# A ViT tower's token attention: scores summed per quarter of the tokens, turned in 32x32 blocks by VectorE, keys formed from gathered pixels

## Chip, cores and metric

One core of one Trainium2 chip runs the whole program in one launch. The metric is the device time of that core in microseconds (us), the median of repeated runs. Lower is better.

## What is computed

The input is 128 images of 64 channels and 64x64 pixels. Stage one makes tokens of it, stage two is a mixture of experts. Cut to what the change touches:

```
x = features.reshape(b, c, h, 4, w, 4)                 # 16 pixels under each token
reduce_feats = x.mean((3, 5))
q  = ln(reduce_feats) @ Wq.T                           # one query per token
kv = ln(unf) @ Wkv.T                                   # keys, values for the 16 pixels
attn  = softmax(einsum('bhpd,bhpnd->bhpn', q * scale, k))    # over the 16 pixels
aggre = einsum('bhpn,bhpnd->bhpd', attn, v)
h = reduce_feats + aggre @ proj_w.T + proj_b
h = layernorm(h + lightning_attention(h))              # chunks of 128 tokens, causal, decayed
h = layernorm(h + moe(h))                              # top 2 of 8 experts
```

All of stage one is in fp32.

## The kernel before

The work of stage one is cut into 128 units. A unit is 128 tokens of two images; the two images' 64 channels fill the 128 partitions. A unit has 2048 pixels per partition, handled as four passes `j` of 512. Each engine runs its own hand-written order, four units (`r` = 0 to 3) to a loop body; semaphores tie the engines together. PE's order is unrolled, the others loop. Because the stages of a unit are spread over several steps, one step of an engine holds the score sums of unit u-1, the weighted sum of values of unit u-2, the query and key projections of the chunk attention of unit u-3, its scores of unit u-4, and so on. Odd `r` (s = 1) has a few more instructions than even `r`.

One step, by the names and lines of before:

- PE, in this order: `selected` (L355, L359) multiplies the products query times key (`kqs`) and the centred squares (`sqs`) by 0/1 selection matrices, which sums them per head into PSUM bank B7, four matmuls of 512 columns each, with the partitions of B7 split in four groups of 32 rows; `scores` (L472) of the chunk attention into banks 0 to 3; `attn_qk` (L446, L447) into B6; `turned` (L370), four 128x128 transposes of the copied sums `ssb` into bank 4 (`SB`); `attn_vk` (L457), which overwrites parts of B6 and B7; then `keys(0)` (L389, L394), `queries` (L431), `values(0)` (L416), chunk attention (L491) around `keys(1)`, `keys(2)`, `aggregated` (L507), `values(1)`, `queries_turned` (L440), `keys(3)`, and three small ones (L512, L520, L527).
- `keys(j)` forms keys into bank 0 and centred pixels into bank 1. Those two banks are also `QB[0]` and `QB[1]` of `scores`, so `keys(0)` waits for the first `mask`.
- ScalarE: `gather(2)` (L597) collects every fourth pixel of `xb` into `xd`; then the copy of B7 to `ssb` (L606), `gather(3)`, then `qT` and `kT` (L615, L616), for which `attn_vk` on PE waits; two squares (L572), copies of `attn_vk`'s result (L626 to L634), `centred(0)` (L579), the rsqrt chain (L648 to L651), `centred(1)`, and so on.
- VectorE: `mask(0)`, `mask(1)` (L883) on the chunk scores; `keys(0)` (L872: keys times query into `kqs`); the reduction `agg` (L894) over what GpSimd has multiplied; `keys(1)`; small ones; `keys(2)`; softmax; `keys(3)`; `aw` (L939), and so on.
- GpSimd: values times weights `pv` (L711, four of 512), which wait for `aw`; two halving adds (L718), for which `agg` waits; then work for other units.

So there is a ring over the engines: `keys(3)` on PE, `kqs` and `aw` on VectorE, `pv` on GpSimd, `agg` and then `kqs` of `keys(1)` on VectorE, and the last part of the chunk attention with `keys(2)`, `values(1)` and `keys(3)` on PE. The other ring stays mostly on PE: `keys(3)`, `selected`, `scores`, `attn_qk`, `attn_vk`, `keys(0)`, `keys(1)`.

Of the kernel before, what the change touches and what calls it, by code (L numbers as in the profile page):

```python
# [13 lines left out]
def vit_tower_kernel(nc, x, ln_q_w, ln_q_b, Wq, ln_kv_w, ln_kv_b, Wkv, proj_w, proj_b,  # L14
                     w_qkv, w_proj, b_proj, slopes, router_w, w1, b1, w2, b2, out):
    P = 128
    B, C, HH, WW = x.shape
    ST = 4
# [64 lines left out]
    with ExitStack() as ctx:  # L83
# [52 lines left out]
        with ExitStack() as early:  # L136
            def sb1(name, shape, dt=F32):
                return early.enter_context(nc.sbuf_tensor(name, shape, dt))
# [25 lines left out]
            sqs = sb1("sqs", [P, ST, PX // ST])  # L164
            ssb = sb1("ssb", [P, PX // ST])
            pv = sb1("pv", [P, N * P])
# [47 lines left out]
            sel_pe = sem("sel_pe")  # L214
            sev_done = sem("sev_done")
            tr_pe = sem("tr_pe")
            rs_ch = sem("rs_ch")
# [45 lines left out]
            xr = x.rearrange("(i q n) c (s a b) w -> q s b i (n c) a w", q=2, n=2, s=2, b=ST)  # L263
            NL = ST
            NV = 2
            NM = 2

            def heads(ap):
                return ap.rearrange("p (m c) -> p m c", c=C)

            def row(ap, n):
# [55 lines left out]
            def _(pe):  # L327
# [16 lines left out]
                def step(i, r):  # L344
# [4 lines left out]
                    def selected():  # L349

                        if there(i, r, 1):
                            pe.wait_ge(kq_done, done(i, r, 1, ST))
                            pe.wait_ge(qq_done, done(i, r, 0, 1))
                            for b in range(ST):
                                nc.tensor.matmul(B7[b * TG:(b + 1) * TG, :], selk[:], kqs[:, b, :], start=True,  # L355
                                                 stop=False)
                            pe.wait_ge(cs_done, done(i, r, 1, ST))
                            for b in range(ST):
                                mm = nc.tensor.matmul(B7[b * TG:(b + 1) * TG, :], selv[:], sqs[:, b, :],  # L359
                                                      start=False, stop=True)  # L360
                            mm.then_inc(sel_pe, 1)

                    def turned():

                        if there(i, r, 1):
                            pe.wait_ge(sev_done, done(i, r, 1, 1))
                            pe.wait_ge(den_done, done(i, r, 2, 1))
                            sv = ssb[:].rearrange("p (t d) -> p d t", d=ST)
                            for d in range(ST):
                                mm = nc.tensor.transpose(SB[:, d * P:(d + 1) * P], sv[:, d, :], ident[:])  # L370
                            mm.then_inc(tr_pe, 1)

                    def keys_free(j):

                        if there(i, r, 0):
                            if j == 0:
                                pe.wait_ge(x_in[r], 16 * NL * (i + 1))
                                pe.wait_ge(mask_done, done(i, r, 4, NM, 1 - NM))
                            pe.wait_ge(kq_done, done(i, r, 1, ST, j))
                            pe.wait_ge(cs_done, done(i, r, 1, ST, j))  # L380

                    def keys(j):

                        if not there(i, r, 0):
                            return
                        xv = xb[:, r, :].rearrange("p (b q) -> p b q", b=ST)
                        for m in range(2):
                            own = slice(m * C, (m + 1) * C)
                            nc.tensor.matmul(KB[own, :],  # L389
                                             w_ckv[own, 2 * P + m * C:2 * P + (m + 1) * C], xv[own, j],  # L390
                                             start=True, stop=True)
                        for m in range(2):
                            own = slice(m * C, (m + 1) * C)
                            mm = nc.tensor.matmul(CB[(1 - m) * C:(2 - m) * C, :],  # L394
                                                  w_ckv[own, m * C:(m + 1) * C], xv[own, j],
                                                  start=True, stop=True)
                        mm.then_inc(kc_pe, 1)

                    def values_free(v):

                        if there(i, r, 0):
                            pe.wait_ge(mask_done, done(i, r, 4, NM))
                            pe.wait_ge(vs_done, done(i, r, 1, NV, v))
                            pe.wait_ge(xd_done, done(i, r, 1, ST, 2 * v + 2))

# [16 lines left out]
                    def queries():  # L422

                        if there(i, r, -1):
                            pe.wait_ge(xs_done, done(i, r, -1, 1))
                            pe.wait_ge(vk_ev, done(i, r, 3, 2))
                            if s == 1:
                                pe.wait_ge(st_ev, pairs(i, r, 0, 2))
                            for m in range(2):
                                own = slice(m * C, (m + 1) * C)  # L430
                                mm = nc.tensor.matmul(B67[:, m, 0:P + HEADS], h1[own, 4 * i + r + 1, 0:P], w_qc[own, :],  # L431
                                                      start=True, stop=True)
                            mm.then_inc(qp_pe, 1)
# [16 lines left out]
                    def attn_vk():  # L450

                        if there(i, r, 3):
                            pe.wait_ge(qk_ev, done(i, r, 3, 2))
                            pe.wait_ge(sev_done, done(i, r, 1, 1))
# [77 lines left out]
                    attn_qk()  # L532
                    turned()
                    keys_free(0)
# [21 lines left out]
            def _(act):  # L556
# [9 lines left out]
                def step(i, r):  # L566
# [22 lines left out]

                    def gather(j, ahead):  # L590

                        if there(i, r, -ahead):
                            f = (r + ahead) % 4
                            if j == 0:
                                act.wait_ge(x_in[f], 16 * NL * (i + 1 + (r + ahead) // 4))
                            act.wait_ge(v_pe, done(i, r, 1 - ahead, NV, j // 2 + 1 - NV))
                            nc.scalar.activation(  # L597
                                xd[:, j, :].rearrange("p (b t) -> p b t", b=ST),
                                xb[:, f, :].rearrange("p (b t d) -> p d b t", b=ST, d=ST)[:, j],
                                ACT.Copy).then_inc(xd_done, 1)  # L600

                    gather(2, 0)
                    if there(i, r, 1):
                        act.wait_ge(sel_pe, done(i, r, 1, 1))
                        act.wait_ge(tr_pe, done(i, r, 2, 1))
                        nc.scalar.activation(ssb[:], B7, ACT.Copy).then_inc(sev_done, 1)  # L606
                    gather(3, 0)
                    if there(i, r, 3):
# [8 lines left out]
                    if there(i, r, 5):  # L617

                        act.wait_ge(lt_done, done(i, r, 5, 1))
                        for m in range(2):  # L620
                            ins = squares(LT[:, m * CR:m * CR + C], ssq[:, m:m + 1], l2[:, m * C:(m + 1) * C])
                        ins.then_inc(ln_sq, 1)
                    if there(i, r, 3):
                        act.wait_ge(vk_pe, done(i, r, 3, 1))
# [17 lines left out]
                    link, n = chain(act, rs_ch, (4 * i + r + 2) * 4)  # L642
                    act.wait_ge(tr_pe, done(i, r, 1, 1))
                    act.wait_ge(den_done, done(i, r, 2, 1))
# [5 lines left out]
                    link(nc.scalar.activation(y0[:], lnv[:], ACT.Exp, scale=-0.5))  # L650
                    nc.scalar.activation(y0s[:], y0[:], ACT.Square).then_inc(rs_ch, 1)  # L651
                    centred(1)
                    values(0)
# [123 lines left out]
            def _(dve):  # L777
# [83 lines left out]
                def step(i, r):  # L861
# [15 lines left out]
                    def mask(f):  # L877

                        if there(i, r, 4):
                            if f == 0:  # L880
# [541 lines left out]
```

## Time and profile before

| | us |
|---|---|
| median of 3 runs | 2465.64 (2463.54 to 2467.04) |
| the profiled execution's own time | 2467.91 |
| its span, first to last instruction | 2466.0 |
| busy in the span: PE, VectorE, ScalarE, GpSimd | 2225.0, 1830.5, 1844.4, 1883.8 |

Stage one takes from about 58 us to about 2040 us, stage two the rest. All engines are busy for most of stage one, so the shares alone don't say which of them sets the pace. The granted clock in the middle of stage one is 1.00, which is the 2.4 GHz level.

### The profile page before, as it was taken

To read this page: it belongs to the slowest core of one execution; us is meant where nothing else is said; L and a number is where in the kernel's file an instruction comes from. 1 tells how busy PE (TensorE), PEld (TensorE's weight loads), DVE (VectorE), ACT (ScalarE), POOL (GpSimd) and SP (SyncE) were. 2 spreads that over 40 slices of the span, in tenths; PEclk is the share of its full clock that TensorE was granted. 3 is DMA by queue.
4 is the path that set the end of the run, shared out by engine and by line. 5 is a ranking of instruction groups with operands and counts; after the bars stand their busy time and mean duration, and the time that the engine had idled before them with its cause. 6 is when DMAs were issued, how large, how long until landed. Compare 5 with 4: busy or idle time off the path is not lost. (4 is left out here: it accounts for less than half of the span.)

```text
span 2466.0 us, 90547 instructions
## 1 busy us (share of the span) xinstructions
PE 2225.0 (90%) x32433; PEld 1025.5 (42%) x32433; DVE 1830.5 (74%) x4000; ACT 1844.4 (75%) x4405; POOL 1883.8 (76%) x2077
## 2 busy tenths in 40 slices
PE   1799999999999999999999999999999976999997
PEld 0344444444444444444444444444444442332222
DVE  4577777777777777777777777777777766777775
ACT  1888888888888888888888888888888854555554
POOL 2788889888889989888898888888888951333333
PEclk9999999999999999999999999999999987999999
DMA  4333333333333333333333333333333200110001
GB/s 83 71 71 70 70 71 73 72 73 72 72 73 71 70 70 70 70 70 70 70 70 70 70 70 70 70 70 70 71 73 73 47 2 1 24 23 21 20 22 28
DMA packets 573782, 147.91 MB, mean 60 GB/s; under 512 B 573504, under 2 KB 573504, under 8 KB 573504
## 3 DMA queue, kind: packets, MB, share of 16 engines
q1 hardware_dynamic: 573504, 143.53, 29.1%
q8 instruction: 256, 4.19, 0.7%
q14 instruction: 22, 0.18, 0.0%
HBM read 135.10 MB, written 8.39 MB: 58 GB/s over the span
## 5 line engine op out<-in xcount | busy, mean ns | idle before, releaser
L711 POOL TENSOR_TENSOR pv<-vs,aw 128x512 f32<-128x512 f32 x512 | 535.7, 1079 | 172.5 <-DVE aw L939 172.5
L597 ACT ACTIVATE xd<-xb 128x512 f32<-128x512 f32 x512 | 589.2, 1186 | 0.0
L389 PE MATMUL ps<-xb,w_ckv 64*64 64x512 f32 x2048 | 551.4, 615 | 5.4 <-DVE kqs L872 4.3
L394 PE MATMUL ps<-xb,w_ckv 64*64 64x512 f32 x2048 | 551.4, 615 | 0.0
L872 DVE TENSOR_TENSOR kqs<-ps,qqT 128x512 f32<-128x512 f32 x512 | 353.8, 691 | 231.1 <-PE ps L394 221.3
L579 ACT ACTIVATE sqs<-ps 128x512 f32<-128x512 f32 x512 | 308.5, 603 | 239.7 <-PE ps L394 239.5
L883 DVE TENSOR_TENSOR sm<-ps,decay 128x1024 f32<-128x1024 f32 x256 | 301.5, 1219 | 149.8 <-PE ps L472 149.8
L765 POOL TENSOR_TENSOR xt<-xb 128x512 f32<-128x512 f32 x256 | 326.2, 1275 | 23.2 <-issue 22.7
L718 POOL TENSOR_TENSOR pv<-pv 128x512 f32<-128x512 f32 x256 | 320.3, 1273 | 0.0
L416 PE MATMUL ps<-w_ckv,xd 64*64 64x64 f32 x16384 | 297.8, 221 | 0.0
L416 PEld LDWEIGHTS ps<-w_ckv,xd 64*64 64x64 f32 x16384 | 262.9, 135 | 33.9 <-issue 1.8
L894 DVE TENSOR_REDUCE agg<-pv 128x128 f32<-128x1024 f32 x128 | 253.5, 1981 | 24.4 <-POOL pv L718 18.9
L586 ACT ACTIVATE vs<-ps 128x1024 f32<-128x1024 f32 x256 | 261.9, 1023 | 0.5 <-PE ps L416 0.5
L1241 ACT ACTIVATE hid<-ps,b1p 128x1024 f32<-128x1024 f32 x128 | 142.7, 1115 | 131.8 <-PE ps L1154 131.7
L1358 DVE TENSOR_TENSOR hid<-ps,hid 128x512 f32<-128x512 f32 x256 | 162.9, 685 | 87.3 <-PE ps L1166 77.7
L491 PE MATMUL ps<-sm,vpad 128*32 128x128 f32 x4096 | 192.0, 284 | 34.6 <-DVE kqs L872 30.4
L768 POOL TENSOR_TENSOR xt<-xt 128x512 f32<-128x512 f32 x128 | 163.9, 1281 | 10.0
L491 PEld LDWEIGHTS ps<-sm,vpad 128*32 128x32 f32 x4096 | 90.6, 109 | 179.7 <-issue 106.8
L1086 POOL TENSOR_TENSOR outb<-y,yrs 128x512 f32<-128x512 f32 x32 | 33.4, 1043 | 154.3 <-DVE yrs L1378 154.3
L472 PE MATMUL ps<-qm,kT 32*128 32x512 f32 x1024 | 148.8, 651 | 0.0
L457 PE MATMUL ps<-w_av,hT 64*128 64x200 f32 x512 | 78.4, 376 | 77.1 <-ACT kT L616 76.7
L355 PE MATMUL ps<-kqs,selk 128*32 128x512 f32 x1024 | 136.4, 605 | 11.7 <-DVE kqs L872 2.7
(227 smaller groups left out, 4145.5 us busy)
## 6 DMA issues: line engine op xcount, KB each, us to landing
xb<-in_x_dram SPq DMA_DIRECT2D x512, 256.0 KB, 4.3
out_dram<-outb SPq DMA_DIRECT2D x128, 64.0 KB, 1.6
w1p<-in_L_ffn_w_dram SPq DMA_DIRECT2D x16, 16.0 KB
w2p<-in_L_ffn_w_dram SPq DMA_DIRECT2D x8, 16.0 KB
b1p<-in_L_ffn_b_dram SPq DMA_DIRECT2D x8, 0.2 KB
b2v<-in_L_ffn_b_dram SPq DMA_DIRECT2D x8, 2.0 KB
sm<-in_L_tok_Wkv_dram SPq DMA_DIRECT2D x4, 16.0 KB, 2.0
w_av<-in_L_attn_w_qkv_dram SPq DMA_DIRECT2D x4, 16.0 KB, 2.1
```

Source lines behind the costliest of these rows:

```text
L389: nc.tensor.matmul(KB[own, :], w_ckv[own, 2 * P + m * C:2 * P + (m + 1) * C], xv[own, j], start=True, stop=True)
L394: mm = nc.tensor.matmul(CB[(1 - m) * C:(2 - m) * C, :], w_ckv[own, m * C:(m + 1) * C], xv[own, j], start=True, stop=True)
L416: mm = nc.tensor.matmul(VB[m][h * C:(h + 1) * C, n * C:(n + 1) * C], xv[own, d, b, h * C:(h + 1) * C], w_ckv[own, P + m * C:P + (m + 1) * ...
L491: mm = nc.tensor.matmul(B5[g * W:(g + 1) * W, 0:P], vpad[:, s, at:at + W], sm[:, (4 * g + jj) * P:(4 * g + jj + 1) * P], start=(jj == 0), ...
L579: nc.scalar.activation(sqs[:, j, :], CB, ACT.Square).then_inc(cs_done, 1)
L586: nc.scalar.activation(vs[:, s, v * 8 * P:(v + 1) * 8 * P].rearrange("p (n m c) -> p m n c", m=2, c=C), ps[:, 2:4, :].rearrange("p m (n c) ...
L597: nc.scalar.activation(xd[:, j, :].rearrange("p (b t) -> p b t", b=ST), xb[:, f, :].rearrange("p (b t d) -> p d b t", b=ST, d=ST)[:, j], A ...
L711: nc.gpsimd.tensor_tensor(pv[:, at].rearrange("p (k d) -> p k d", d=D), vs[:, s, at].rearrange("p (k d) -> p k d", d=D), aw[:, j * W4:(j + ...
L718: nc.gpsimd.tensor_tensor(pv[:, j * 4 * P:(j + 1) * 4 * P], pv[:, j * 4 * P:(j + 1) * 4 * P], pv[:, (j + 2) * 4 * P:(j + 3) * 4 * P], ALU. ...
L765: ins = nc.gpsimd.tensor_tensor(xt[:, h * H:(h + 1) * H], xb[:, f, h * H:(h + 1) * H], xb[:, f, (h + 2) * H:(h + 3) * H], ALU.add)
L872: V.tensor_tensor(kqs[:, j, :].rearrange("p (t d) -> p t d", d=ST), KB.rearrange("p (t d) -> p t d", d=ST), qqT[:, s, :].unsqueeze(2).to_b ...
L883: V.tensor_tensor(sm[:, f * 1024:(f + 1) * 1024].rearrange("p (h c) -> p h c", c=P), ps[:, 2 * f:2 * f + 2, :].rearrange("p g (h c) -> p ( ...
```

## The change

`selected` now takes the columns of `kqs` and `sqs` in another split: its four matmuls each take a quarter of the tokens (32) with all 16 pixels, where they took a pass of four image rows. Each 32x32 block of B7 then holds 32 score columns (16 of them keys' heads) against 32 tokens, so one block transpose of VectorE, B7 into `SB`, gives the layout that the softmax wants. The copy to `ssb` and PE's four transposes are gone. For the order of columns to fit, the keys are formed from `xd` (the gathered pixels) and no longer from `xb`, and VectorE's product `kqs` runs over [pass row, token] with the query repeated per row. ScalarE's `gather(3)` is split in two halves that stand later in its order. `attn_vk` and `queries` wait for the block transpose (`turn_done`).

```diff
@@ PE @@
-                            for b in range(ST):
-                                nc.tensor.matmul(B7[b * TG:(b + 1) * TG, :], selk[:], kqs[:, b, :], start=True,
-                                                 stop=False)
+                            for g in range(P // TG):
+                                nc.tensor.matmul(quarter(B7[g * TG:(g + 1) * TG, :]), selk[:], of_quarter(kqs, g),
+                                                 start=True, stop=False)
...
-                    def turned():
-
-                        if there(i, r, 1):
-                            pe.wait_ge(sev_done, done(i, r, 1, 1))
-                            pe.wait_ge(den_done, done(i, r, 2, 1))
-                            sv = ssb[:].rearrange("p (t d) -> p d t", d=ST)
-                            for d in range(ST):
-                                mm = nc.tensor.transpose(SB[:, d * P:(d + 1) * P], sv[:, d, :], ident[:])
-                            mm.then_inc(tr_pe, 1)
...
                             if j == 0:
-                                pe.wait_ge(x_in[r], 16 * NL * (i + 1))
                                 pe.wait_ge(mask_done, done(i, r, 4, NM, 1 - NM))
+                            pe.wait_ge(xd_done, done(i, r, 1, XP, j + 1 if j < ST - 1 else XP))
...
-                                             w_ckv[own, 2 * P + m * C:2 * P + (m + 1) * C], xv[own, j],
+                                             w_ckv[own, 2 * P + m * C:2 * P + (m + 1) * C], xd[own, j, :],
...
+                            pe.wait_ge(turn_done, done(i, r, 1, 1))        # queries, attn_vk
@@ ScalarE @@
                     gather(2, 0)
-                    if there(i, r, 1):
-                        act.wait_ge(sel_pe, done(i, r, 1, 1))
-                        act.wait_ge(tr_pe, done(i, r, 2, 1))
-                        nc.scalar.activation(ssb[:], B7, ACT.Copy).then_inc(sev_done, 1)
-                    gather(3, 0)
                     if there(i, r, 3):
...
                         ins.then_inc(ln_sq, 1)
+                    gather(3, 0, 0, ST // 2)
                     if there(i, r, 3):
...
                     nc.scalar.activation(y0s[:], y0[:], ACT.Square).then_inc(rs_ch, 1)
+                    gather(3, 0, ST // 2, ST)
                     centred(1)
@@ VectorE @@
-                            V.tensor_tensor(kqs[:, j, :].rearrange("p (t d) -> p t d", d=ST),
-                                            KB.rearrange("p (t d) -> p t d", d=ST),
-                                            qqT[:, s, :].unsqueeze(2).to_broadcast([P, P, ST]),
+                            V.tensor_tensor(kqs[:, j, :].rearrange("p (b t) -> p b t", b=ST),
+                                            KB.rearrange("p (b t) -> p b t", b=ST),
+                                            qqT[:, s, :].unsqueeze(1).to_broadcast([P, ST, P]),
                                             ALU.mult).then_inc(kq_done, 1)
...
+                    if there(i, r, 1):
+                        dve.wait_ge(sel_pe, done(i, r, 1, 1))
+                        V.transpose(SB, B7).then_inc(turn_done, 1)
                     mask(0)
                     mask(1)
                     keys(0)
```

On ScalarE, from the first gather of an odd step to its `centred(0)`, the order before is this (`xd` is a gather, `ssb` the copy, `l,ssq` the squares):

```order
L597 ACTIVATE xd<-xb 128x512 x2
L606 ACTIVATE ssb<-ps 128x512
L597 ACTIVATE xd<-xb 128x512
L615 ACTIVATE qT<-ps 128x128
L616 ACTIVATE kT<-ps 128x128
L572 ACTIVATE l,ssq<-ps 128x64 x2
L626 ACTIVATE vpad<-ps 128x16x8
```

The same place in the changed kernel:

```order
L591 ACTIVATE xd<-xb 128x512 [waits v_pe] x2
L604 ACTIVATE qT<-ps 128x128 [waits o_done,qd_done,qm_done,sc_done]
L605 ACTIVATE kT<-ps 128x128
L566 ACTIVATE l,ssq<-ps 128x64 [waits lt_done]
L566 ACTIVATE l,ssq<-ps 128x64
L591 ACTIVATE xd<-xb 128x256 [waits v_pe]
L616 ACTIVATE vpad<-ps 128x16x8 [waits lt_done,vk_pe]
```

The copy and a whole gather no longer stand before `qT`; half a gather stands before `vpad`, and the other half behind the rsqrt chain. On VectorE, at the turn from one step to the next, the changed kernel has one row more, the block transpose, ahead of the masks (`sm`):

```order
L958 TENSOR_TENSOR ps<-ps,htok 128x144
L880 STREAM_TRANSPOSE ps<-ps 128x512 [waits sel_pe]
L873 REGISTER_ALU [waits o_done]
L874 TENSOR_TENSOR sm<-ps,decay 128x1024 [waits sc_done]
L873 REGISTER_ALU
L874 TENSOR_TENSOR sm<-ps,decay 128x1024 [waits sc_done]
```

Every other VectorE row keeps its place; PE loses the row L370 between L447 and L457 and keeps the rest.

## Rows read from the trace of the kernel before

**Rows 1.** The page: PE in the span; who waited for whom (total, times, longest):
```profile
PE 2225.0 (90%) x32433; PEld 1025.5 (42%) x32433; DVE 1830.5 (74%) x4000; ACT 1844.4 (75%) x4405; POOL 1883.8 (76%) x2077
...
PE ps L457 <- ACT kT L616: 76.7, 126, 0.9
```

**Rows 2.** Timeline of PE, two units: start, duration, work, [idle before]:
```profile
1009.39 1.06 PE L355 MATMUL ps<-kqs,selk 128*32 128x512 f32 x8
...
1024.89 1.06 PE L355 MATMUL ps<-kqs,selk 128*32 128x512 f32 x8
1025.77 1.04 PE L359 MATMUL ps<-sqs,selv 128*32 128x512 f32 x8
1026.74 1.14 PE L472 MATMUL ps<-qm,kT 32*128 32x512 f32 x8
...
1028.14 0.39 PE L447 MATMUL ps<-hT,w_ak 128*128 128x128 f32 x2
1028.36 0.64 PE L370 MATMUL ps<-ident,ssb 128*128 128x128 f32 x4
1029.59 0.61 PE L457 MATMUL ps<-w_av,hT 64*128 64x200 f32 x4 [0.58 <-ACT kT L616]
...
1033.52 0.59 PE L394 MATMUL ps<-xb,w_ckv 64*64 64x512 f32 x2
...
1039.83 1.06 PE L355 MATMUL ps<-kqs,selk 128*32 128x512 f32 x8
```

**Rows 3.** Timeline of ScalarE in the second of these units:
```profile
1025.23 2.23 ACT L597 ACTIVATE xd<-xb 128x512 f32<-128x512 f32 x2
1027.33 0.62 ACT L606 ACTIVATE ssb<-ps 128x512 f32<-128x512 f32 x1
1027.80 1.20 ACT L597 ACTIVATE xd<-xb 128x512 f32<-128x512 f32 x1
1028.87 0.30 ACT L615 ACTIVATE qT<-ps 128x128 f32<-128x128 f32 x1
1029.03 0.31 ACT L616 ACTIVATE kT<-ps 128x128 f32<-128x128 f32 x1
...
1034.18 0.60 ACT L579 ACTIVATE sqs<-ps 128x512 f32<-128x512 f32 x1 [0.75 <-PE ps L394]
```

**Rows 4.** Timeline of VectorE: the masks of two units:
```profile
1027.94 2.36 DVE L883 TENSOR_TENSOR sm<-ps,decay 128x1024 f32<-128x1024 f32 x2 [1.30 <-PE ps L472]
...
1042.89 2.35 DVE L883 TENSOR_TENSOR sm<-ps,decay 128x1024 f32<-128x1024 f32 x2 [0.91 <-PE ps L472]
```

**Rows 5.** Timeline of VectorE: the reduction and `keys(1)` in three units:
```profile
1016.64 2.00 DVE L894 TENSOR_REDUCE agg<-pv 128x128 f32<-128x1024 f32 x1
1018.84 0.69 DVE L872 TENSOR_TENSOR kqs<-ps,qqT 128x512 f32<-128x512 f32 x1 [0.20 <-PE ps L394]
...
1032.32 1.96 DVE L894 TENSOR_REDUCE agg<-pv 128x128 f32<-128x1024 f32 x1 [0.19 <-POOL pv L718]
1034.21 0.67 DVE L872 TENSOR_TENSOR kqs<-ps,qqT 128x512 f32<-128x512 f32 x1
...
1062.59 1.98 DVE L894 TENSOR_REDUCE agg<-pv 128x128 f32<-128x1024 f32 x1 [0.16 <-POOL pv L718]
1064.64 0.69 DVE L872 TENSOR_TENSOR kqs<-ps,qqT 128x512 f32<-128x512 f32 x1
```

**Rows 6.** GpSimd: its adds in the timeline, and its multiplications on the page:
```profile
1029.70 2.50 POOL L718 TENSOR_TENSOR pv<-pv 128x512 f32<-128x512 f32 x2
...
L711 POOL TENSOR_TENSOR pv<-vs,aw 128x512 f32<-128x512 f32 x512 | 535.7, 1079 | 172.5 <-DVE aw L939 172.5
```

**Rows 7.** Groups by shape, 1000 to 1600 us: busy, mean ns | idle before:
```profile
L370 PE MATMUL ps<-ident,ssb 128*128 128x128 f32 x156 | 25.0, 282 | 0.0
...
L440 PE MATMUL ps<-ident,q 128*128 128x128 f32 x39 | 12.8, 328 | 0.0
```

**Rows 8.** Timeline of PE, the second unit of the program:
```profile
71.44 0.75 PE L370 MATMUL ps<-ident,ssb 128*128 128x128 f32 x4 [1.01 <-ACT ssb L606]
```

More of the change, by code:

```diff
@@ L164, in vit_tower_kernel @@
             sqs = sb1("sqs", [P, ST, PX // ST])
-            ssb = sb1("ssb", [P, PX // ST])
             pv = sb1("pv", [P, N * P])
@@ L214, in vit_tower_kernel @@
             sel_pe = sem("sel_pe")
-            sev_done = sem("sev_done")
-            tr_pe = sem("tr_pe")
+            turn_done = sem("turn_done")
             rs_ch = sem("rs_ch")
@@ L264, in vit_tower_kernel @@
             NL = ST
+            XP = ST + 1
             NV = 2
@@ L269, in heads, with quarter, of_quarter @@
                 return ap.rearrange("p (m c) -> p m c", c=C)
+            def quarter(ap):
+                return ap.rearrange("p (n t) -> p n t", t=P // 4)
+            def of_quarter(t, g):
+                return t[:].rearrange("p d (b t) -> p (d b) t", t=P)[:, :, g * P // 4:(g + 1) * P // 4]
             def row(ap, n):
@@ L353, in selected @@
                             pe.wait_ge(qq_done, done(i, r, 0, 1))
-                            for b in range(ST):
-                                nc.tensor.matmul(B7[b * TG:(b + 1) * TG, :], selk[:], kqs[:, b, :], start=True,
-                                                 stop=False)
+                            for g in range(P // TG):
+                                nc.tensor.matmul(quarter(B7[g * TG:(g + 1) * TG, :]), selk[:], of_quarter(kqs, g),
+                                                 start=True, stop=False)
                             pe.wait_ge(cs_done, done(i, r, 1, ST))
-                            for b in range(ST):
-                                mm = nc.tensor.matmul(B7[b * TG:(b + 1) * TG, :], selv[:], sqs[:, b, :],
+                            for g in range(P // TG):
+                                mm = nc.tensor.matmul(quarter(B7[g * TG:(g + 1) * TG, :]), selv[:], of_quarter(sqs, g),
                                                       start=False, stop=True)
                             mm.then_inc(sel_pe, 1)
-                    def turned():
-                        if there(i, r, 1):
-                            pe.wait_ge(sev_done, done(i, r, 1, 1))
-                            pe.wait_ge(den_done, done(i, r, 2, 1))
-                            sv = ssb[:].rearrange("p (t d) -> p d t", d=ST)
-                            for d in range(ST):
-                                mm = nc.tensor.transpose(SB[:, d * P:(d + 1) * P], sv[:, d, :], ident[:])
-                            mm.then_inc(tr_pe, 1)
                     def keys_free(j):
@@ L385, in keys @@
                             return
-                        xv = xb[:, r, :].rearrange("p (b q) -> p b q", b=ST)
                         for m in range(2):
@@ L394, in keys @@
                             mm = nc.tensor.matmul(CB[(1 - m) * C:(2 - m) * C, :],
-                                                  w_ckv[own, m * C:(m + 1) * C], xv[own, j],
+                                                  w_ckv[own, m * C:(m + 1) * C], xd[own, j, :],
                                                   start=True, stop=True)
@@ L403, in values_free @@
                             pe.wait_ge(vs_done, done(i, r, 1, NV, v))
-                            pe.wait_ge(xd_done, done(i, r, 1, ST, 2 * v + 2))
+                            pe.wait_ge(xd_done, done(i, r, 1, XP, 2 if v == 0 else XP))
                     def values(v):
@@ L453, in attn_vk @@
                             pe.wait_ge(qk_ev, done(i, r, 3, 2))
-                            pe.wait_ge(sev_done, done(i, r, 1, 1))
+                            pe.wait_ge(turn_done, done(i, r, 1, 1))
                             for m in range(2):
@@ L532, in step @@
                     attn_qk()
-                    turned()
                     keys_free(0)
@@ L588, in values, with gather @@
                                 ps[:, 2:4, :].rearrange("p m (n c) -> p m n c", c=C), ACT.Copy).then_inc(vs_done, 1)
-                    def gather(j, ahead):
+                    def gather(j, ahead, b0=0, b1=ST):
                         if there(i, r, -ahead):
@@ L597, in gather @@
                             nc.scalar.activation(
-                                xd[:, j, :].rearrange("p (b t) -> p b t", b=ST),
-                                xb[:, f, :].rearrange("p (b t d) -> p d b t", b=ST, d=ST)[:, j],
+                                xd[:, j, :].rearrange("p (b t) -> p b t", b=ST)[:, b0:b1],
+                                xb[:, f, :].rearrange("p (b t d) -> p d b t", b=ST, d=ST)[:, j, b0:b1],
                                 ACT.Copy).then_inc(xd_done, 1)
                     gather(2, 0)
-                    if there(i, r, 1):
-                        act.wait_ge(sel_pe, done(i, r, 1, 1))
-                        act.wait_ge(tr_pe, done(i, r, 2, 1))
-                        nc.scalar.activation(ssb[:], B7, ACT.Copy).then_inc(sev_done, 1)
-                    gather(3, 0)
                     if there(i, r, 3):
@@ L642, in step @@
                     link, n = chain(act, rs_ch, (4 * i + r + 2) * 4)
-                    act.wait_ge(tr_pe, done(i, r, 1, 1))
+                    act.wait_ge(turn_done, done(i, r, 1, 1))
                     act.wait_ge(den_done, done(i, r, 2, 1))
```

## The prediction, made before the changed kernel ran

> **What bounds the kernel now.** The first view is the page with the busy shares [rows 1]. PE is busy 90% of the span, but that only says where to look. The second is the chain of waits, in which one line of PE has a wait in 126 of 128 units: `attn_vk` (L457) waits for ScalarE's `kT`, 76.7 us in all, 0.61 us each. The third is the timeline, and it shows why [rows 2, 3]. ScalarE goes from two gathers (1025.23) through the copy `ssb` and a third gather to `qT` at 1028.87 with no idle time between, although the matmul that `qT` reads (L447) had ended at 1028.14 + 0.39 = 1028.53. So `kT` is late because ScalarE is busy with other things, and the four transposes L370 lie inside that wait: they take no time of their own on the path. A unit starts at L355, and two units take 1039.83 - 1009.39 = 30.44 us [rows 2], 15.22 us each.
>
> The fourth view is VectorE around the reduction `agg` [rows 5], and it shows a second bound. In the unit of 1032.32 `agg` had waited for GpSimd, whose adds end at 1029.70 + 2.50 = 1032.20 [rows 6], and `kqs` of `keys(1)` starts at 1034.21 right at `agg`'s end (1034.28, records overlap by 0.07). PE's `keys(1)` ended at 1033.52 + 0.59 = 1034.11, and PE then waits for that `kqs`. GpSimd's multiplications in turn wait for VectorE's `aw`, 172.5 us in all [rows 6], and `aw` comes from PE's `keys(3)`. That is a closed ring over PE, VectorE and GpSimd, in which the change touches nothing. The two rings run nearly level, and whichever is longer in a unit sets it.
>
> **The change, part by part.**
>
> *PE's four transposes go.* 0.28 us each by the group [rows 7], 128 x 4 x 0.282 = 144 us of busy time; overlapped they take 1028.36 to 1029.00 of a unit. On the path they are worth nothing while `kT` comes at 1029.34 (1029.03 + 0.31).
>
> *`ssb` and a whole gather go from before `qT`.* ScalarE's two gathers end at 1027.46, so `qT` then waits for L447 alone and starts by about 1028.57 where it started at 1028.87: `kT` comes 0.30 us earlier. PE's L457 started 0.25 us behind `kT`'s end, so it could start at 1029.29.
>
> *What is late next: `mask(0)`.* `attn_vk` stands behind the wait of `keys(0)` for the first mask. The two masks start at 1027.94 and take 2.36 us together [rows 4]; the first is done after about 1.22, at 1029.16. The way from VectorE to PE is 0.05 us at the least and 0.25 at the most, as with `kT`: L457 at 1029.21 to 1029.41. With the `kT` path as the other limit, L457 comes 0.18 to 0.30 us earlier than 1029.59. I take 0.24.
>
> *The block transpose on VectorE.* The trace has no such instruction. It waits for L359, which ends at 1025.77 + 1.04 = 1026.81, and the masks can't start before L472 has ended at 1027.88. VectorE sits idle before the masks for 1.30 us in the even units and 0.91 in the tightest odd ones [rows 4]. So the room is between 0.91 and 1.07 us. The nearest rows of 512 columns out of PSUM take 0.69 us [rows 5]; from there the price per column is (1.22 - 0.69)/512 = 1.04 ns. Below this it can't go for 512 columns by any row here. Upwards, two passes over the data would be 0.69 + 0.53 = 1.22 us, four passes 2.28 us. I take 0.70, the price of the row that is nearest in shape and in where it reads: it fits into the idle time and costs nothing. Its cover is thin: past 0.9 to 1.07 us each further 0.1 us moves the masks, and with them L457, by 0.1.
>
> The Trainium skill's page "Vector Engine (DVE) Microarchitecture Reference", section 3.8, says that the 32x32 array is pipelined to one element per cycle and lane; the rows' 1.04 ns per column is such a pace, but no row here shows a transpose. The page "VectorE: DVE Perf Modes", section "The three transpose paths", gives 311 ns for 128x128 in bf16; four such shapes behind one start-up would be an estimate of about 0.8 us, still inside the room, and the sum would be the same.
>
> *`selected` in strided columns.* The moving operand now comes in runs of 32 columns. The L370 transposes read every fourth element of `ssb` and took 282 ns, the contiguous L440 328 ns [rows 7]: steps in the moving operand cost nothing that shows. Lower bound 0; upper bound, if short runs cost as much as a second pass over one of the two groups, 0.9 us per unit. I take 0.
>
> *Keys from `xd`.* Same shapes and counts on PE. They wait for gathers: passes 0 to 2 are gathered before the step's `qT`, 3 us or more ahead. Pass 3 is whole only once the second half is done, ahead of `sqs` of `keys(1)`, some 2 us before `values(1)` and `keys(3)` want it. `kqs` with the query repeated per row reads 512 columns as before: 0.69 us.
>
> *`gather(3)` in halves.* A 512-column copy takes 0.62 and a 128-column one 0.30 us [rows 3], so about 0.19 is start-up; a strided half is 0.19 + (1.20 - 0.19)/2 = 0.70 us, both together 0.2 more than the whole. The first half stands before `vpad`, where ScalarE waits for the end of L457: that was 1029.59 + 0.61 = 1030.20, is 1029.96 at my gain, and the two squares behind `kT` leave room from about 1029.3, so the half ends at about 1030.0: level with it. The second stands where ScalarE sat idle 0.75 us before `sqs` [rows 3]: it fits too. If it ran over by 0.05 nothing would follow, since `kqs` (0.69) ends behind `sqs` (0.60) and PE waits for both. Without that cover it would cost its excess in every unit.
>
> *The sum.* PE's own ring gains 0.24 us in a unit as far as `keys(1)`. There it meets `agg`. Taking the 0.07 us overlap as the earliest start, `kqs` could start earlier by 1018.84 - 1018.57 = 0.27 us in the odd unit, by 0 in the even unit of 1034.21 and by 1064.64 - 1064.50 = 0.14 in the next even one [rows 5]; the pattern repeats every four units, two of them odd. Gains: 0.24, 0, 0.24, 0.14, so 0.62 in four, 0.155 per unit. With the bounds 0.18 and 0.27 in place of 0.24 it is 0.125 to 0.17. Full units run for some 1890 us, 124 of them: 19 us (15.5 to 21). At the start, before `agg` exists, PE waits 1.01 us for `ssb` and then turns for 0.7 [rows 8]: 1.7 us gained once. In all 21 us. The profiled execution would go from 2467.9 to about 2447. It lay 2.3 us above the median of the runs, so the forecast there is 2465.6 - 20.6 = 2445.
>
> **The rivals.**
>
> *A. Slower, through the block transpose.* If it takes longer than 1.07 us, masks, `attn_vk`, `keys(0)` and all behind them slip in each unit. The gain of 0.24 us is eaten at about 1.25 to 1.35 us; from there it is slower. Two passes (1.22) give about zero, four passes (2.28) put the masks 1.2 to 1.35 us late, net 1.0 per unit, 124 us: 2590. For it: no row shows the operation, and it reads and writes PSUM. Against it: the VectorE rows out of PSUM keep to about one column per 1.04 ns, whatever they compute [rows 4, 5]. Chance 0.12.
>
> *B. No change.* The GpSimd ring already sets every unit, and what PE gains is given back before `keys(1)`'s `kqs`. For it: one unit in four has no slack. Against it: the odd units show `kqs` waiting 0.20 us for PE's L394 and not for `agg` [rows 5]. It would also come about if the half gathers or the strided sums cost 0.15 us in a unit. Time 2461 to 2470. Chance 0.13.
>
> *C. Much faster.* PE is the bound by its busy share, and the 0.5 to 0.6 us of transposes that overlap leaves in each unit come out of the time, or the wait behind them as well: 0.6 x 124 = 75 us, 2390. Against it: `kT` can't come before L447, 0.76 us ahead of where L457 would start, and the `agg` ring has at most 0.27. Chance 0.05.
>
> *D. The `agg` ring is all that is left,* PE's gain being larger than I take: 0.27, 0, 0.27, 0.14 is 0.17 per unit, and should the even units gain their small overlap as well, 0.2: 2465.6 - 27 = 2439. Chance 0.10, below my own case.
>
> **How the numbers follow.** My case (2440 to 2455) has 0.60. The likeliest time is 2445. The range reaches from D's end, 2438, up into B, 2462; left out are A, C and a part of B. For this kernel 0.2%, 5 us, is about what a measurement can tell from no change. Faster by more: my case, C and D, 0.75. Within: B and the two-pass part of A, 0.13. Slower: the rest of A and a dearer `selected`, 0.12.
>
> **What the changed profile would show.** L370's row is gone and L457 starts about 0.75 us behind the end of L447, still waiting, now for `kT` or the mask. The block transpose takes about 0.70 us and the idle time before the masks falls from 1.1-1.3 to about 0.3 us, with the masks' start behind L472 unchanged. `kqs` of `keys(1)` starts at `agg`'s end in nearly every unit, and GpSimd's idle time before its multiplications (172.5 us) falls by about 20 us. ScalarE's busy time falls by 128 x 0.42 = 54 us. I am wrong if the transpose is above 1.07 us, if the selection matmuls are longer than 0.6 us, or if PE's wait at L457 merely moves to another place on its ring, such as `queries` waiting for the copies behind the half gather.

## The result and the profile after

The changed kernel takes 2455.59 us, median of 6 runs (2451.05 to 2457.4), against 2467.03 (2463.54 to 2469.5) for the kernel before on the same chips: 11.4 us less, ratio 0.9953, 95% interval 0.9941 to 0.9966. The forecast was 20.6 us less. Its profiled span is 2452.8 us, 13.2 below the 2466.0 of before. One run of a later experiment, at a granted clock of 0.68, took 2985.8 us and is left out of that experiment's median.

The page of the changed kernel, beside [rows 1]; the second row is from its list of who waited for whom, and so are the two behind it:

```profile
PE 2167.6 (88%) x31921; PEld 969.5 (40%) x31921; DVE 1915.4 (78%) x4128; ACT 1796.7 (73%) x4405; POOL 1885.4 (77%) x2077
...
PE ps L452 <- ACT kT L605: 59.3, 62, 1.0
...
PE ps L452 <- DVE sm L874: 53.7, 66, 1.1
DVE agg L888 <- POOL pv L709: 52.1, 127, 3.6
```

L452 is the L457 of before. It now waits 113 us where it waited 76.7: the transposes went, and the wait in which they lay became visible. The profile puts the wait down to `kT` in 62 units and to a mask in 66, by which of them ended last, but the end of the wait follows `kT` alone, as the rows of ScalarE below show. `agg` waits for GpSimd in 127 units.

PE's timeline over two units, to be read beside [rows 2]:

```profile
1006.06 1.06 PE L360 MATMUL ps<-kqs,selk 128*32 128x512 f32 x8
...
1009.31 0.39 PE L442 MATMUL ps<-hT,w_ak 128*128 128x128 f32 x2
1010.43 0.61 PE L452 MATMUL ps<-w_av,hT 64*128 64x200 f32 x4 [0.73 <-DVE sm L874]
...
1016.03 0.42 PE L486 MATMUL ps<-sm,vpad 128*32 128x128 f32 x8 [0.36 <-DVE kqs L863]
...
1021.34 1.06 PE L360 MATMUL ps<-kqs,selk 128*32 128x512 f32 x8
...
1024.59 0.39 PE L442 MATMUL ps<-hT,w_ak 128*128 128x128 f32 x2
1025.99 0.61 PE L452 MATMUL ps<-w_av,hT 64*128 64x200 f32 x4 [1.02 <-ACT kT L605]
```

L452 starts 4.37 us into the first unit and 4.65 into the second, where L457 started at 4.71 to 4.73. ScalarE's `kT` in the same two units:

```profile
1009.91 0.27 ACT L605 ACTIVATE kT<-ps 128x128 f32<-128x128 f32 x1
...
1025.47 0.27 ACT L605 ACTIVATE kT<-ps 128x128 f32<-128x128 f32 x1
```

It ends at 1010.18 and 1025.74, and PE starts L452 0.25 us behind it both times, as before and in all four kinds of unit. The first mask is done 0.09 us ahead of L452 in the closest kind and 0.24 to 0.38 ahead in the others. VectorE in the same two units, beside [rows 4, 5]:

```profile
1008.05 0.73 DVE L880 STREAM_TRANSPOSE ps<-ps 128x512 f32<-128x512 f32 x1
1009.12 2.36 DVE L874 TENSOR_TENSOR sm<-ps,decay 128x1024 f32<-128x1024 f32 x2 [0.33 <-PE ps L467]
...
1013.33 2.00 DVE L888 TENSOR_REDUCE agg<-pv 128x128 f32<-128x1024 f32 x1 [0.51 <-POOL pv L709]
1015.25 0.69 DVE L863 TENSOR_TENSOR kqs<-ps,qqT 128x512 f32<-128x512 f32 x1
...
1028.78 2.00 DVE L888 TENSOR_REDUCE agg<-pv 128x128 f32<-128x1024 f32 x1 [0.24 <-POOL pv L709]
1030.70 0.68 DVE L863 TENSOR_TENSOR kqs<-ps,qqT 128x512 f32<-128x512 f32 x1
```

The block transpose takes 0.73 us (0.719 to 0.732 over 128), fits ahead of the masks, and 0.33 us stay idle. `kqs` starts 0.08 us ahead of `agg`'s recorded end in both units: the ring over GpSimd sets these two. But PE's L486, which waits for that `kqs`, starts 1016.03 - 1015.25 = 0.78 us behind its start. Before it was 0.73 to 0.74 (1034.21 to 1034.94, 1018.84 to 1019.58).

To see a unit as a whole, the table takes the median of each instant over 109 units in the steady middle of both traces, in us from the unit's first selection matmul. The units come in four kinds that follow each other in turn. "Lead" is how much earlier the changed kernel is.

| kind | 1 | 2 | 3 | 4 | mean |
|---|---|---|---|---|---|
| `qT` starts: before | 4.00 | 3.98 | 3.99 | 3.98 | |
| `qT` starts: after | 3.83 | 3.88 | 3.67 | 3.96 | |
| L457 / L452: lead | 0.20 | 0.13 | 0.35 | 0.05 | 0.18 |
| `kqs` of `keys(1)`: lead | 0.20 | 0.12 | 0.27 | -0.02 | 0.14 |
| PE restarts behind it: lead | 0.16 | 0.08 | 0.24 | -0.07 | 0.10 |
| length of the unit: before | 15.51 | 14.94 | 15.50 | 14.96 | 15.243 |
| length of the unit: after | 15.35 | 14.86 | 15.27 | 15.03 | 15.142 |

In kinds 1 and 2 PE's lead reaches `kqs` whole; in kinds 3 and 4 `agg` takes 0.08 and 0.07 us of it. So the 0.10 us of a unit are what is left of 0.14 when PE restarts 0.045 us later.

The rest of the difference lies at the ends of stage one. In the first units PE is really ahead: `keys(0)` of the second unit starts at 70.71 and not at 72.12, where the transposes of [rows 8] stood. It then waits longer for GpSimd, and restarts at 89.47 where it restarted at 90.42. These are stretches of 10 us of the two kernels, before and then after (the columns: length, then busy us and count of PE, PEld, VectorE, ScalarE, GpSimd, then PE's granted clock, DMA share, GB/s):

```profile
90.00:100.00 10.00, 7.73 (x110) 3.78 (x112) 5.67 (x18) 7.91 (x13) 8.24 (x10) 1.00 0.48 97
```

```profile
90.00:100.00 10.00, 8.93 (x104) 3.94 (x96) 5.49 (x15) 6.78 (x12) 6.01 (x8) 0.66 0.32 71
100.00:110.00 10.00, 7.65 (x162) 4.37 (x162) 6.59 (x15) 7.35 (x21) 9.84 (x11) 0.88 0.21 39
```

PE's rows of the changed kernel there:

```profile
89.47 0.65 PE L383 MATMUL ps<-xd,w_ckv 64*64 64x512 f32 x2 [4.35 <-DVE kqs L863]
...
91.35 1.99 PE L410 MATMUL ps<-w_ckv,xd 64*64 64x64 f32 x64
```

PE stood idle for 4.35 us (2.50 before), and behind it the clock went to its lower level, 1.2 GHz, for a while: `values(1)` took 1.99 us where it takes 1.16. The fourth `selected` starts at 112.46 us where it started at 109.84, so the lead of 0.95 us has become a lag of 2.6. At the last one the lead is 10.2 us (1989.40 for 1999.63). In the drain that follows, before had PE at the lower level more of the time (L472 in 2.09 us three times, after twice), and stage two's first PE matmul comes 13.9 us earlier (2035.37 for 2049.29). These two ends are of single executions and are not shown to come from the change: in five of the experiments below (ScalarE's order alone, the gather whole, the block transpose twice, the wait for L442 last, the waits for gathers elsewhere) the fourth `selected` starts at 109.8 to 111.6 us, and 464 to 467 us lie between the last one and the end, where it is 466.4 before and 463.4 after.

### The profile page after: what moved, and what is told of

Same layout as the page of the kernel before. It is cut to its first block and busy times, and to the rows that moved or that the text cites. A ratio compares the mean times of both kernels' runs of the same rounds, so it can differ in the third digit from the quotient of the medians.

```text
span 2452.8 us, 89492 instructions
## 1 busy us (share of the span) xinstructions
PE 2167.6 (88%) x31921; PEld 969.5 (40%) x31921; DVE 1915.4 (78%) x4128; ACT 1796.7 (73%) x4405; POOL 1885.4 (77%) x2077
## 5 line engine op out<-in xcount | busy, mean ns | idle before, releaser
L591 ACT ACTIVATE xd<-xb 128x512 f32<-128x512 f32 (+1 forms) x640 | 609.7, 981 | 0.0
L383 PE MATMUL ps<-xd,w_ckv 64*64 64x512 f32 x2048 | 553.1, 617 | 8.1 <-DVE kqs L863 7.1
L388 PE MATMUL ps<-xd,w_ckv 64*64 64x512 f32 x2048 | 553.0, 617 | 0.0
L486 PE MATMUL ps<-sm,vpad 128*32 128x128 f32 x4096 | 192.7, 282 | 44.5 <-DVE kqs L863 40.2
L452 PE MATMUL ps<-w_av,hT 64*128 64x200 f32 x512 | 78.4, 376 | 113.0 <-ACT kT L605 59.3
L486 PEld LDWEIGHTS ps<-sm,vpad 128*32 128x32 f32 x4096 | 94.2, 109 | 186.2 <-issue 176.9
L604 ACT ACTIVATE qT<-ps 128x128 f32<-128x128 f32 x128 | 35.5, 278 | 165.7 <-PE ps L442 165.7
```

Source lines behind the costliest of these rows:

```text
L383: nc.tensor.matmul(KB[own, :], w_ckv[own, 2 * P + m * C:2 * P + (m + 1) * C], xd[own, j, :], start=True, stop=True)
L388: mm = nc.tensor.matmul(CB[(1 - m) * C:(2 - m) * C, :], w_ckv[own, m * C:(m + 1) * C], xd[own, j, :], start=True, stop=True)
L486: mm = nc.tensor.matmul(B5[g * W:(g + 1) * W, 0:P], vpad[:, s, at:at + W], sm[:, (4 * g + jj) * P:(4 * g + jj + 1) * P], start=(jj == 0), ...
L591: nc.scalar.activation(xd[:, j, :].rearrange("p (b t) -> p b t", b=ST)[:, b0:b1], xb[:, f, :].rearrange("p (b t d) -> p d b t", b=ST, d=ST ...
```

## The experiments

Each was timed four to six times beside the kernel before, on the same chip. The ratios are to the kernel before; the changed kernel stands at 0.9953.

**ScalarE's order alone.** The kernel before, with the gather cut and moved (and the count of gathers that `values(1)` waits for, which follows from it), and nothing else:

```diff
                         nc.scalar.activation(ssb[:], B7, ACT.Copy).then_inc(sev_done, 1)
-                    gather(3, 0)
...
                         ins.then_inc(ln_sq, 1)
+                    gather(3, 0, 0, ST // 2)
...
                     nc.scalar.activation(y0s[:], y0[:], ACT.Square).then_inc(rs_ch, 1)
+                    gather(3, 0, ST // 2, ST)
                     centred(1)
```

> The kernel before with one part of the change alone: the third gather of ScalarE is cut in two halves that stand behind the two squares and behind the rsqrt chain. The copy ssb, PE's four transposes and the keys from xb all stay. Theory (two rings, the gain is an earlier kT): all of the change's gain is here, PE's transposes being hidden in the wait for kT: 2452 to 2459, ratio 0.995. Rival (the gain is PE's 144 us of transposes or the block transpose on VectorE): no gain, 2465 to 2469.

Measured: 2450.3 us, ratio 0.9924 (0.991 to 0.9937). This is below the range I gave, and more than the whole change gives. `qT` starts at 3.83, 3.88, 3.67 and 3.96 us in the four kinds of unit, the very instants of the changed kernel, with PE's transposes still in place. Its `agg` and `kqs`, and PE's restart:

```profile
1009.81 2.00 DVE L896 TENSOR_REDUCE agg<-pv 128x128 f32<-128x1024 f32 x1 [0.50 <-POOL pv L720]
1011.72 0.69 DVE L874 TENSOR_TENSOR kqs<-ps,qqT 128x512 f32<-128x512 f32 x1
```

```profile
1012.46 0.42 PE L492 MATMUL ps<-sm,vpad 128*32 128x128 f32 x8 [0.29 <-DVE kqs L874]
```

The restart is 0.74 us behind `kqs`, and a unit is 15.100 us long. So the gain of the change is the order on ScalarE, and the other parts together take 5 us back.

**The gather whole.** The changed kernel with `gather(3, 0)` right behind `gather(2, 0)`:

> The changed kernel with the third gather whole again and right behind the second, ahead of qT. It should end about where PE's L442 ends, so kT stays within 0.05 us of the changed kernel. Two rings: 2452 to 2458, no difference from the changed kernel. Rival (the half gathers delay sqs or the restart of PE behind keys(1), 0.04 us in a unit): 2449 to 2451. Rival (kT is late again): 2462 or more.

Measured: 2454.5 us, ratio 0.9948 (0.9934 to 0.9962), the changed kernel's time; `qT` at the same instants. Cutting the gather costs nothing and gives nothing. What helped was to take the copy *or* a gather away from before `qT`: both together are more than ScalarE's idle time there can use, since L442 then sets it.

**Keys from `xb` in strides.** The changed kernel with `xv[own, j]` of `xb` "p (b t d) -> p d b t" as the moving operand of `keys`, and without the waits for gathers:

> The changed kernel with the keys formed from xb in strides of four pixels in place of xd, so that keys wait for no gather. If the added waits for gathers cost the 0.045 us by which PE restarts later behind keys(1) in each unit: 2449 to 2451. If they cost nothing and strides in the moving operand cost nothing: 2453 to 2458. If strided columns slow a matmul: its L383 group longer than 614 ns and the time above 2465.

Measured: 2898.28 us, ratio 1.1738 (1.1722 to 1.1754). Groups by shape, 1000 to 1600 us:

```profile
L384 PE MATMUL ps<-xb,w_ckv 64*64 64x512 f32 x516 | 257.2, 1081 | 0.0
...
L360 PE MATMUL ps<-kqs,selk 128*32 128x512 f32 x256 | 34.1, 605 | 2.4 <-DVE kqs L864 0.2
```

The same keys in the changed kernel, from `xd`:

```profile
L383 PE MATMUL ps<-xd,w_ckv 64*64 64x512 f32 x634 | 170.6, 614 | 0.0
```

A matmul whose moving operand takes every fourth fp32 element, 16 bytes apart, takes 1081 ns where the contiguous one takes 614. The selection matmuls in runs of 32 columns stay at 605, as before the change. The Trainium skill's page "Advanced Engine Details and Errata", section "SBUF Cachelines", has 16-byte lines in SBUF and a penalty where each access falls in another line. By that rule steps of 16 bytes pay the penalty and runs of 128 bytes do not, and the two rows agree. The L370 rows, on which I had leaned [rows 7], could not tell of this: a row names the moving operand first (`kqs,selk`), so in `ident,ssb` the strided `ssb` was the operand of the weight load, and what moved was the contiguous identity. The kernel also answers its first question: with no wait for gathers, L487 starts 0.74 us behind `kqs` in all four kinds.

**The block transpose twice.** `V.transpose(ssb[:], B7)` ahead of the real one:

> The changed kernel with a second block transpose of B7 (into a spare tile) ahead of the real one: 0.62 to 0.73 us more on VectorE where 0.33 us are idle. Two rings: masks start 0.30 to 0.40 us later, L452 0 to 0.3 us later by kind of unit, keys(1) late in three kinds of four: +0.10 to 0.16 us per unit, 2466 to 2475. Rival (VectorE has room, since the agg ring sets the pace): 2453 to 2458.

Measured: 2458.54 us, ratio 0.9961 (0.9947 to 0.9975), 3 us above the changed kernel, which the intervals hardly part, and less than expected. VectorE's timeline:

```profile
1007.80 0.72 DVE L881 STREAM_TRANSPOSE ssb<-ps 128x512 f32<-128x512 f32 x1
1008.44 0.69 DVE L882 STREAM_TRANSPOSE ps<-ps 128x512 f32<-128x512 f32 x1
1009.04 2.33 DVE L875 TENSOR_TENSOR sm<-ps,decay 128x1024 f32<-128x1024 f32 x2
```

The extra one costs 0.64 us; the masks start 0.17 to 0.23 us later (the room had been 0.33 plus what lay ahead of the first). L453 is late by 0.11 only in the kind of unit where the mask had been 0.09 us ahead, and there it now starts 0.05 us behind the mask; in the others `kT` covers it, but for 0.02 us in one. The unit grows by 0.025 us. So rival A, slower through the transpose, was further off than I had thought: at 1.36 us in all, as much as two passes, it takes a quarter of the gain.

**The wait for L442 last.** In the changed kernel `qT` starts 0.03 to 0.32 us behind L442's end:

```diff
-                        act.wait_ge(qk_pe, done(i, r, 3, 1))
                         act.wait_ge(sc_done, done(i, r, 5, 4))
...
                             act.wait_ge(qd_done, pairs(i, r, -2))
+                        act.wait_ge(qk_pe, done(i, r, 3, 1))
```

> The changed kernel with ScalarE's waits ahead of qT in another order: the wait for PE's L442 stands last, behind four that have long been met. In the changed kernel qT starts 0.03 to 0.32 us behind L442's end, by kind of unit. If this is the time of the waits that follow the last one to be met, qT starts within 0.1 us of it in all units and L452 up to 0.25 us earlier. Two rings (GpSimd's ring sets three units of four): the time gains 0 to 4 us, 2451 to 2456. Rival (PE's ring sets the pace): 0.15 us in a unit, 2435 to 2440.

Measured: 2455.74 us, ratio 0.9952 (0.9939 to 0.9966). `qT` now starts at 3.76, 3.76, 3.76 and 3.67, and L452 at 4.45, 4.45, 4.45 and 4.37: 0.07, 0.13 and 0.29 us earlier in three kinds and 0.08 later in one. So the order of three or four met waits and an open one moves `qT` by up to 0.29 us, and why it differs by kind is not shown. The time does not move: `agg` holds `kqs` at 9.18 to 9.38, where it started at 9.18 to 9.36.

**GpSimd's work cut by an eighth.** 448 columns in each multiplication, so that the kernel leaves out an eighth of the products:

> The changed kernel with GpSimd's four multiplications 448 columns wide in place of 512; an eighth of the products is left out (those columns of pv stay at zero), so that GpSimd's ring is about 0.5 us shorter in a unit. Two nearly level rings: PE's takes over at once, 0.03 to 0.08 us gained in a unit, 2446 to 2452. Rival (GpSimd's ring alone bounds): 0.4 to 0.5 us in a unit, 2395 to 2405. Rival (PE alone bounds): no change, 2455.

Measured: 2448.69 us, ratio 0.9925 (0.9912 to 0.9939). `agg` ends 0.33 to 0.45 us earlier, and of that 0.03 us reach the unit. `kqs` waits for PE again.

**Both together.**

> The wait order of e5 and the shorter multiplications of e6 together (an eighth of the products left out). Two rings: both are shorter, so this gains more than the sum of the two alone, 0.18 to 0.30 us in a unit against the changed kernel: 2418 to 2434. If one ring alone bounds, it equals the better one of the two alone.

Measured: 2436.68 us, ratio 0.9876 (0.9861 to 0.9891). Alone they give 0 and 7 us, together 19: the mark of two rings that are nearly level. The time lies just above the range I gave; a unit is 15.003 us, 0.139 shorter.

**A complete kernel on both rings, first try.** `keys(3)` in the middle of `values(1)`:

> A complete kernel: the changed one with e5's wait order, keys(3) on PE ahead of the second half of values(1), and ScalarE's order after it (centred(3), qqT, exp, the copy of values(1), then the gathers). kqs of keys(3) is then free to start when the softmax rows end, about 0.25 us earlier, and aw with it: GpSimd's ring 0.25 us shorter, PE's 0.1 to 0.25. Two rings: 2425 to 2440. Rival (the copy of values(1) or the gathers come too late for scores or qT): no gain, 2455 or more.

Measured: 2457.79 us, ratio 0.996 (0.9946 to 0.9974): no gain. GpSimd's ring did get shorter (`agg` ends at 8.8 to 9.2 us), but PE's lost 0.20 us in every second unit. The two halves of `values(1)` take 0.67 and 0.62 us with `keys(3)` between them, from start to next start, where the whole took 1.09. In the other units nothing is lost: there a wait of 0.15 us ahead of the first selection matmul is gone. The miss is in that step, not in the rings.

**The waits for gathers put elsewhere.** The changed kernel with

```diff
                             if j == 0:
+                                pe.wait_ge(xd_done, done(i, r, 1, XP, 1))
                                 pe.wait_ge(mask_done, done(i, r, 4, NM, 1 - NM))
-                            pe.wait_ge(xd_done, done(i, r, 1, XP, j + 1 if j < ST - 1 else XP))
                             pe.wait_ge(kq_done, done(i, r, 1, ST, j))
...
-                            pe.wait_ge(xd_done, done(i, r, 1, XP, 2 if v == 0 else XP))
+                            pe.wait_ge(xd_done, done(i, r, 1, XP, 3 if v == 0 else XP))
```

> The changed kernel with its waits of keys(1) to keys(3) on the gathers put elsewhere: keys(0) waits for one gather, values(0) for three, values(1) for all, so the restart of PE behind kqs of keys(1) has two waits as before and not three. Theory (the third wait, long met, costs PE 0.04 to 0.05 us at that restart): L486 starts 0.74 us behind kqs and not 0.79, and the time is 2448 to 2452. Rival (the 0.045 us comes from the keys' columns in another order): 2455, and 0.79 stays.

Measured: 2450.52 us, median of five, ratio 0.9937 (0.9924 to 0.995). VectorE's `kqs` and PE's restart, 0.74 us apart:

```profile
1011.45 0.68 DVE L863 TENSOR_TENSOR kqs<-ps,qqT 128x512 f32<-128x512 f32 x1
```

```profile
1012.19 0.42 PE L486 MATMUL ps<-sm,vpad 128*32 128x128 f32 x8 [0.29 <-DVE kqs L863]
```

**One met wait more in the kernel before.** `pe.wait_ge(xd_done, done(i, r, 1, ST, j + 1))` ahead of the two waits in `keys_free`:

> The kernel before with one wait more ahead of each keys(j): for the gather of pass j, which is long done. If a met wait costs PE 0.04 to 0.05 us at each restart: L491 starts 0.79 us behind kqs of keys(1) and not 0.75, the time is 5 to 6 us longer, 2472 to 2474, ratio 1.002. Rival: no difference, 2467.

Measured: 2476.5 us, ratio 1.0036 (1.0023 to 1.0049), 9 us longer, more than the 5 to 6 expected. The restart moved as expected, 1024.29 - 1023.50 = 0.79:

```profile
1023.50 0.69 DVE L873 TENSOR_TENSOR kqs<-ps,qqT 128x512 f32<-128x512 f32 x1 [0.37 <-PE ps L395]
```

```profile
1024.29 0.43 PE L492 MATMUL ps<-sm,vpad 128*32 128x128 f32 x8 [0.29 <-DVE kqs L873]
```

The unit is 15.308 us, 0.065 more than before: 0.05 are the restart's, and the other one or two hundredths are not traced to a place (`keys(0)`, `keys(2)` and `keys(3)` have such a wait too).

**A complete kernel on both rings, second try.** PE's order and ScalarE's, on top of the two placings of waits above:

```diff
                     aggregated()
-                    values(1)
-                    keys_free(3)
                     queries_turned()
-                    keys(3)
-                    projected()
                     attended()
                     state()
+                    keys_free(3)
+                    keys(3)
+                    values(1)
+                    projected()
```

> A complete kernel meant to shorten both rings: the changed one with e5's wait order, e10's placing of the gather waits, and on PE the small matmuls (L435, L515, L522) directly behind L502 to fill the time until kqs of keys(2) is done, then keys(3), then values(1) whole (e8 lost 0.20 us where it cut values(1) in two); ScalarE in the matching order. GpSimd's ring as in e8, with about 0.4 us to spare, PE's ring 14.88 to 14.96 us per unit on average where the changed kernel has 15.14: 2425 to 2434. Rival (a small matmul waits for h1 or q2, or a copy comes too late): 2445 or more.

Measured: 2414.31 us, 5 runs (2413.05 to 2415.3), ratio 0.9788 (0.9775 to 0.9801): 52 us under the kernel before and 41 under the changed one, 11 us better than the best I expected. PE's timeline at the place, in an odd unit:

```profile
1027.16 0.33 PE L502 MATMUL ps<-ident,aggn 128*128 128x128 f32 x1
1027.33 0.27 PE L435 MATMUL ps<-ident,q 128*128 128x128 f32 x1
1027.44 0.41 PE L515 MATMUL ps<-w_ap,oT 128*128 128x144 f32 x2
1028.05 0.65 PE L383 MATMUL ps<-xd,w_ckv 64*64 64x512 f32 x2 [0.20 <-DVE kqs L863]
```

The small matmuls fill all but 0.20 us of the wait for `kqs` of `keys(2)`. From PE's restart to the next unit it is 5.04 and 4.67 us where it was 5.30 and 4.89, with the small ones closer together in one group (what follows L435 starts 0.11 us behind it, where it started 0.25) and the wait before the first selection matmul gone. GpSimd's multiplications start 0.23 to 0.30 us earlier in the unit. What each of the four parts gives in this kernel was not run apart. A unit is 14.788 us long.

## Why the prediction was right, and where it was off

The direction held, and so did the mechanism in its main line: an earlier `kT`, caught by the ring over GpSimd. The time lies inside the range (2438 to 2462), just above my own case (2440 to 2455) and 10.6 us above the number. Several steps missed. By the steps of the working:

- *`kT` was late because of ScalarE, the transposes were free.* Shown: ScalarE's order alone gives the gain, 18.7 us of 2469, and the busy 144 us of transposes are worth nothing.
- *`mask(0)` and `kT` are the next limits of L457, 0.24 us earlier.* Only `kT` is: L452 starts 0.25 us behind it in every kind of unit, and the mask comes close, to within about 0.04 us, in one. The lead is 0.18 on average. I had `qT` start 0.04 us behind L442. It does so in one kind of unit and up to 0.32 late in another; the order of the waits bears on it, by the run with the open wait last.
- *The `agg` ring catches part of it and leaves 0.155 us per unit.* `kqs` is 0.142 earlier. The two-ring reading is shown by the runs with one ring shorter and with both. That the number fits to a hundredth is in part luck: the ring took 0.04 of a lead of 0.18, where I had it take 0.085 of 0.24.
- *The block transpose fits at 0.70 us.* 0.73, masks unmoved, 0.33 idle.
- *Strided selection costs nothing.* True at runs of 32 columns, but my reason was wrong: in the rows that I read, the strided operand was that of the weight load and not the moving one. As the moving operand, steps of 16 bytes cost 467 ns on top of a matmul's 614.
- *Keys from `xd` cost nothing, since the gathers are done early.* This is the term that was mis-sized. The gathers are early, yet the wait itself, standing with two others ahead of PE's restart, costs 0.045 us in each unit, 5.6 us in 124. Moved away, 5.1 us come back (2455.6 to 2450.5); added to the kernel before, it costs 9. I had counted waits only by what they wait for.
- *1.7 us gained at the start.* It was 0.95 us gained up to PE's restart at 89.47 and then, by the fourth `selected`, a lag of 2.6, in a stretch at the lower clock. Single executions differ in this: the kernel with ScalarE's order alone had PE idle for 2.49 us there and showed a clock of 0.84 only from 100 us on.
- *GpSimd idle 20 us less, ScalarE busy 54 us less.* It was 10.7 and 47.7.

Summed over the profiled executions: 12.8 us from the steady units (0.101 x 124, and a little at their ends), 2.6 lost in the fill, 3.7 gained in the drain, 0.7 lost in stage two, 13.2 in all. The forecast had 19 and 1.7. That the drain gave back what the fill lost is luck too.

With its waits placed better the changed kernel (2450.5) equals the kernel that has ScalarE's new order alone (2450.3). The turn on VectorE and the keys from the gathered pixels were thus worth nothing by themselves here. Not shown is what they are worth in the last kernel, where PE's ring is the bound in more of the units: it was not run with PE's transposes put back. Nor is it shown why `agg` takes 2.00 us and not 1.98 in the changed kernel.

## What to carry to other kernels

Where two rings over the engines are nearly level, measure how much each may shrink before the other takes over, and expect a change on one to return only that much; work on both at once. Before crediting a removal of busy time, look whether that work lies inside a wait: here 144 us of it did. And treat each wait ahead of an engine's restart as an instruction with a price: put waits that are long met elsewhere, and try the one that is met last at the end; here that moved `qT` between 0.29 us earlier and 0.08 later, by kind of unit. Before reading a stride's price from a row, look which operand of it has the stride.

## What the runs showed of the hardware

- A block transpose of 128x512 fp32 from PSUM to PSUM on VectorE: 0.73 us, and 0.69 directly behind another; into SBUF 0.71.
- A fp32 matmul of 512 moving columns: 614 ns contiguous, 605 (in the 128x32 shape) in runs of 32 columns, 1081 with one element in four.
- A third wait, already met, ahead of PE's restart: 0.04 to 0.05 us. ScalarE's open wait ahead of three or four met ones, against behind them: from 0.08 us earlier to 0.29 later, by kind of unit.
- `values` in one group of 64 small matmuls: 1.09 us from its start to that of the next; in two groups of 32: 1.29.
- The granted clock was 0.66 over the 10 us behind a 4.35 us idle time of PE, after 1.00. Behind one of 2.50 us in the kernel before it stayed at 1.00; in that kernel with one wait more it was 0.83 over the 10 us around one of 2.53. So the length of the idle time alone does not tell.
